# Row scores in two row tiles of the array, with the denominators' sums moved

## The chip, the cores and the metric

The kernel runs on one core of one Trainium2 chip. The metric is the device time in microseconds (us) of one execution. Three runs of the kernel before were timed, and one execution was profiled.

## The reference, cut to what matters

One transformer layer: layer norm, an attention in which each of 16 query heads meets 8 value heads and a second softmax mixes the 8 results, a projection, a feed-forward with relu, then a second feed-forward with ternary weights and gelu. Batch 4, sequence 1024, width 128, head width HD = 8. What the change touches is the attention's score:

```
q = _lin(xn, Wq, bq).reshape(b, n, H, HD) / np.sqrt(HD).astype(np.float32)
k = _lin(xn, Wk, bk).reshape(b, n, H, HD)
score = jax.nn.softmax(jnp.einsum('bihd,bjhd->bhij', q, k), axis=-1)
v = _lin(xn, Wv, bv).reshape(b, n, R, HD)
out = jnp.einsum('bhij,bjrd->bihrd', score, v)
qv = _lin(xn, Wqv, bqv).reshape(b, n, H, 1, QK) / np.sqrt(QK).astype(np.float32)
qv = jnp.broadcast_to(qv, (b, n, H, R, QK))
comp = jnp.concatenate([qv, out], axis=-1) @ Ws.T + bs
comp = jax.nn.softmax(comp, axis=3)
out = (comp * out).sum(axis=3).reshape(b, n, DIM)
```

## The kernel before, in words

**Units, steps, groups.** A unit u is one (batch, head) pair; there are 64. Four units, the slots s = 0 to 3, make a group G, and there are 16 groups. A unit is worked through in eight steps t, each of 128 of the 1024 positions, so the loop has 512 steps. Four engines run the same plan `group(G, first, last, along)`, one function for each, and meet at semaphores. In the first eleven groups (`along`) the projections of later rows run in the gaps.

**Operands.** Queries and keys of a unit are 8 wide in f32. Each is split into three bf16 parts, high, mid and low, whose sum is the f32 value. The nine products of parts are one contraction over 72 rows (`PROD_ROWS`): `q_op` and `k_op` hold 72 rows of parts in the order that pairs each with each. Two more rows (`MAX_PARTS`) of `q_op` carry the row maximum in two bf16 pieces, against rows of -1 in `k_op`, so that column scores over 74 rows (`ROWS`) come out with the maximum already taken off. The parts are stored in DRAM (`store`, L300) and loaded repeated, one unit at a time (`load_scores`, L108: one transfer for the keys, three for the queries), by the SP queue, three units ahead.

**A step on TensorE.** First `col_scores` (L1155): keys of this step against all queries, 128 x 1024 in two banks, which ScalarE turns into `prob` by an exponential (L1280). Then `row_scores` (L1136) of a step twelve ahead (`LEAD`): queries of that step against all keys, into two banks `row_bank`, whose maxima VectorE takes (L1330). Then `values` (L1165) of the step before: `prob` against the 64 value columns, in f32. Each product has 64 weight columns (`COLUMN_TILES`), and two products stand beside each other on the two halves of the array's columns. An f32 product is two passes in the trace, a transpose in f32 one.

**Around the steps.** POOL adds the `prob` tiles in pairs (L1439) and by accumulating transfers (L1444), for the softmax's denominators; `denominators` (L1002) sums them over partitions with a one-hot f32 weight of 32 columns, twice a group for two units each, at steps (s, t) = (0, 6) and (2, 6), into `den_bank`. At (0, 6) of the next group ScalarE copies the bank to `denT`, and at (1, 6) `turn_den` (L1019) turns it by four transposes, right after `turn_out` (L1011), which turns each unit's output by four transposes at t = 6. VectorE adds the two halves of each sum and takes reciprocals (step "denominators" of `Mixing.step`), and works the second softmax off by a written plan (`PLAN`): logit sums, scaling, query part, maxima, shift, totals, normalizers, weights at (2, 6), outputs in slot 3. The logits lie in a PSUM bank of their own, `logit_bank`.

**The preparation** (`prepare`, L664 on) transposes the weights (L831: Wq, Wk; L832: Wv, which has 64 rows), projects the first ten row tiles, splits and stores them, and builds the first unit's operands on chip with a 0/1 matrix `pick` (L821). Ahead of the loop TensorE scores the rows of the first unit and of half of the second.

## Time and profile before

| what | us |
|---|---|
| median of 3 runs | 1216.78 |
| lowest and highest run | 1216.39, 1217.58 |
| span of the profiled execution, first to last instruction | 1215.6 |
| PE busy | 1171.3 (96%) |
| DVE busy | 954.5 (79%) |
| ACT busy | 756.3 (62%) |
| POOL busy | 953.5 (78%) |

The page gives the profiled execution's time as its span. PE is TensorE's matmuls and PEld its weight loads, which overlap them; DVE is VectorE, ACT ScalarE, POOL GpSimd, SP the queue of most transfers. The ends of matmuls are modelled: a record is longer than the time from one matmul to the next, so lengths of work on PE are best read from start to start. The granted clock of TensorE was 0.988 of full speed over the span. In the groups, `line engine op out<-in shapes xcount | busy us, mean ns of one | idle before it, and what ended that`.

### The profile page before, as it was taken

The page shows a single profiled execution, that of the slowest core. Times are in us where ns is not written, and L with a number is a line of the kernel's source. Part 1 is how long each engine was busy: PE and PEld are TensorE (multiplying, and loading weights), DVE is VectorE, ACT ScalarE, POOL GpSimd, SP SyncE. Part 2 cuts the span into 40 slices and gives each one's busy share as a digit, 9 for nine tenths or more (in the row PEclk, how much of TensorE's full clock was granted, in tenths as well). Part 3 has the DMA queues.
Part 4 walks back from the last instruction along what each step waited for, and adds up shares of the span by engine and source line. Part 5 has one row for each costly group of instructions (what it writes and reads, how often), then busy time and mean ns, then how long its engine had stood idle before and what let it go on. Part 6 is the DMA issues. An engine that isn't in the chain of part 4 may idle for free.

```text
span 1215.6 us, 27630 instructions
## 1 busy us (share of the span) xinstructions
PE 1171.3 (96%) x8021; PEld 542.5 (45%) x8021; DVE 954.5 (79%) x2139; ACT 756.3 (62%) x1461; POOL 953.5 (78%) x564
## 2 busy tenths in 40 slices
PE   4899999999999999999999999999999999997898
PEld 2244444444444444444444444444444444444675
DVE  7876787888888887878787888787888878768762
ACT  4166667666666767666666676666666666664453
POOL 4387898989898898989898989897988878883321
PEclk9699999999999999999999999999999999999999
DMA  5334444443444344434444443444443444330000
GB/s 131 102 68 104 97 93 103 95 105 79 109 97 110 86 100 92 98 86 96 101 91 106 95 105 80 111 99 97 97 97 85 92 95 96 68 71 8 18 26 26
DMA packets 55609, 106.84 MB, mean 88 GB/s; under 512 B 6132, under 2 KB 25044, under 8 KB 55572
## 3 DMA queue, kind: packets, MB, share of 16 engines
q0 software_dynamic: 18784, 67.70, 29.4%
q1 hardware_dynamic: 36006, 38.35, 9.9%
q10 hardware_dynamic: 782, 0.33, 0.1%
q8 instruction: 19, 0.31, 0.1%
q14 instruction: 18, 0.15, 0.0%
HBM read 22.21 MB, written 8.39 MB: 25 GB/s over the span
## 4 chain that ended last, share of the span: by engine, by line
PE 85%; DVE 7%; issue 2%; DMA 1%; DVEq 1%; POOL 1%; ACT 0%; POOLq 0%; ACTq 0%
PE out_bank L1165 33%; PE row_bank L1136 17%; PE col_bank L1155 17%; PE den_bank L1002 5%; DVE rowmax L1330 3%; PE down_bank L1589 2%; PE turn_bank L1011 2%; DVE att_all L391 2%; DMA q_op<-max_rows 1%; PE turn_bank L256 1%; PE mid_bank L1609 1%; DVE norm_normed L586 1%; PE out_bank L1579 1%; PE wide L1579 1%; PE den_bank L1019 1%
## 5 line engine op out<-in xcount | busy, mean ns | idle before, releaser
L1330 DVE TENSOR_REDUCE rowmax<-row_bank 128x1 f32<-128x512 f32 x1024 | 662.8, 685 | 181.8 <-PE row_bank L1136 177.7
L1280 ACT ACTIVATE prob<-col_bank 128x512 f32<-128x512 f32 x1024 | 554.6, 594 | 263.5 <-PE col_bank L1155 262.5
L1165 PE MATMUL out_bank<-prob,v_op 128*64 128x512 f32 x2048 | 534.8, 594 | 0.2 <-ACT prob L1280 0.2
L1439 POOL TENSOR_TENSOR addend<-prob 128x1024 f32<-128x1024 f32 x128 | 323.1, 2524 | 46.7 <-ACT prob L1280 46.7
L1439 POOL TENSOR_TENSOR quad<-prob 128x1024 f32<-128x1024 f32 x128 | 335.0, 2618 | 17.3 <-ACT prob L1280 17.2
L1136 PE MATMUL row_bank<-k_op,q_op 72*64 72x512 bf16 x2048 | 326.8, 387 | 7.1 <-DVE rowmax L1330 4.8
L1155 PE MATMUL col_bank<-q_op,k_op 74*64 74x512 bf16 x2048 | 317.1, 382 | 2.6 <-DMA q_op<-max_rows 1.6
L1155 PEld LDWEIGHTS col_bank<-q_op,k_op 74*64 74x64 bf16 x2048 | 117.9, 109 | 246.2 <-ACT prob L1280 206.5
L1136 PEld LDWEIGHTS row_bank<-k_op,q_op 72*64 72x64 bf16 x2048 | 122.4, 109 | 146.7 <-DVE rowmax L1330 55.1
L1165 PEld LDWEIGHTS out_bank<-prob,v_op 128*64 128x64 f32 x2048 | 153.1, 136 | 67.6 <-issue 8.2
L1444 POOL DMA_DIRECT2D quad<-addend x128 | 112.4, 878 | 77.5 <-POOL addend L1439 72.9
L405 POOL TENSOR_TENSOR product<-mix_in,rows 128x2048 f32<-128x2048 f32 x16 | 77.1, 4816 | 2.0 <-DVE att_all L391 2.0
L578 POOL TENSOR_TENSOR norm_rstd<-norm_moment,minus_half 128x4 f32<-128x4 f32 x16 | 16.6, 1039 | 71.2 <-DVE norm_moment L573 71.1
L391 DVE TENSOR_REDUCE att_all<-product 128x256 f32 (+2 forms) x76 | 70.9, 935 | 0.1
L413 POOL TENSOR_TENSOR product<-mix_in,logit 128x2048 f32<-128x2048 f32 x16 | 60.9, 3805 | 3.6 <-DVE logit L387 3.6
L1002 PE MATMUL den_bank<-quad,onehot 128*32 128x512 f32 x512 | 61.6, 598 | 0.0
L1028 ACT ACTIVATE outT<-out_bank 128x512 f32<-128x512 f32 x64 | 38.2, 598 | 33.1 <-PE out_bank L1165 33.1
L1011 PEld LDWEIGHTS turn_bank<-identf,outT 128*128 128x128 f32 x256 | 26.8, 140 | 52.4 <-issue 52.4
L1267 ACT ACTIVATE max_rows<-turn_bank 16x128 bf16<-16x128 f32 x64 | 17.1, 267 | 48.9 <-PE turn_bank L1146 30.8
L1011 PE MATMUL turn_bank<-identf,outT 128*128 128x128 f32 x256 | 42.0, 286 | 0.3 <-ACT outT L1028 0.3
L355 DVE TENSOR_REDUCE logit_bank<-product 128x32 f32<-128x256 f32 (+1 forms) x60 | 40.3, 672 | 0.0
L1033 ACT ACTIVATE mix_in<-turn_bank 128x512 f32 (+1 forms) x64 | 38.6, 603 | 0.3 <-PE turn_bank L1011 0.3
(207 smaller groups left out, 809.8 us busy)
## 6 DMA issues: line engine op xcount, KB each, us to landing
quad<-addend POOLq DMA_DIRECT2D x128, 512.0 KB, 5.7
k_op<-k_parts SPq DMA_DIRECT2D x63, 144.0 KB
q_op<-q_parts SPq DMA_DIRECT2D x189, 48.0 KB
v_op<-v_all SPq DMA_DIRECT2D x32, 256.0 KB, 5.8
q_parts<-along_parts SPq DMA_DIRECT2D x11, 192.0 KB, 2.1
k_parts<-along_parts SPq DMA_DIRECT2D x33, 64.0 KB, 2.1
out<-y_out SPq DMA_DIRECT2D x8, 256.0 KB, 2.3
q_op<-max_rows SPq DMA_DIRECT2D x64, 4.0 KB
```

The costliest lines, as they stand in the source:

```text
L391: last = self.nc.vector.tensor_reduce(self.res.att[:, ds(b * TB + first, end - first), ds(g * SLOTS * HD, SLOTS * HD)] .rearrange("p e (s ...
L405: pool.tensor_tensor(self.product[:, :, :, :].rearrange("p m r d -> p (m r) d"), self.values_of(G), again(self.res.rows[:, R_WS + QK:R_WS ...
L413: pool.tensor_tensor(self.product[:, :, :, :].rearrange("p m r d -> p (m r) d"), self.values_of(G), spread(self.logit[:, :, :].rearrange(" ...
L1002: last = self.nc.tensor.matmul(self.den_bank[q:q + 32, :], self.onehot[:, slot, :], self.halves(self.quad[:, QUAD_SET[slot], k, :])[:, :, ...
L1011: last = self.nc.tensor.transpose(self.turn_bank[:, c * P:(c + 1) * P], self.outT[:, c * P:(c + 1) * P], self.res.identf[:, :])
L1136: last = nc.tensor.matmul(row_bank[h][c * VW:(c + 1) * VW, :], q_op[slot][0:PROD_ROWS, t * P + c * VW:t * P + (c + 1) * VW], k_op[slot][0: ...
L1155: last = nc.tensor.matmul(col_bank[h][c * VW:(c + 1) * VW, :], k_op[slot][0:ROWS, t * P + c * VW:t * P + (c + 1) * VW], q_op[slot][0:ROWS, ...
L1165: last = nc.tensor.matmul(out_bank[ih * VW:(ih + 1) * VW, :], v_op[slot // 2][:, t, :], outs.halves(prob[:, t, :])[:, :, ih, :], start=(t ...
L1280: nc.scalar.activation(prob[:, t, h * HALF:(h + 1) * HALF], col_bank[h][:, :], ACT.Exp).then_inc(exp_done, 1)
L1330: nc.vector.tensor_reduce(rowmax[:, parity, t, h:h + 1], row_bank[h][:, :], AX.X, ALU.max).then_inc(max_done, 1)
L1439: pool.tensor_tensor(dst, prob[:, 2 * k, :], prob[:, 2 * k + 1, :], ALU.add).then_inc(pair_done, 1)
L1444: pool.dma_start(quad[:, QUAD_SET[slot], k, :], addend[:, k, :], accum_op=ALU.add).then_inc(quad_in[k], DMA)
```

## The change

- The operands have eight blocks of 8 rows in rows 0 to 63 and seven in rows 64 to 119, with the two rows of the maximum behind them (122 rows in all). The first six blocks of both row tiles hold the six larger products of parts; the blocks behind hold the smaller ones, with some key parts doubled. Rows 0 to 47, or 64 to 111, alone give the row scores; all 122 rows give twice the column scores, and the exponential takes them times 0.5 (the rows against the maximum hold -2).
- `row_scores` is two matmuls of 48 rows and 128 weight columns, one from each row tile, one for each half of the keys. Three banks: the first half always in bank 0, the second in bank 1 or 2 by turns; both wait for the first maximum of the step before.
- The logits move into `den_bank`. `turn_den` becomes four f32 products with `denT` as weights and an 8-column 0/1 matrix `den_pick`, which adds the halves, so VectorE's reduction goes; it moves from (1, 6) to (1, 1). The denominators of slots 0 and 1 move from (2, 6) to (2, 7), behind a wait for the group's weights.
- A unit is loaded by five transfers in place of four. The parts are kept in eight slots, POOL doubles two of them (`double`), and a pair of row tiles is stored by seven transfers in place of four. The preparation builds `pick` by 13 POOL instructions in place of six.

```
+K_BLOCKS = ("mid", "high", "mid", "high", "high", "low", "twice low", "twice mid")
+Q_BLOCKS = ("high", "mid", "mid", "low", "high", "high", "mid", "low")
+LARGE_ROWS = 6 * HD
+ROW_TILES = (slice(0, LARGE_ROWS), slice(P // 2, P // 2 + LARGE_ROWS))
+PROD_ROWS = P // 2 + 7 * HD
...
     def load_scores(self, sp, u, slot):
...
+        def rows(op, first, source, begin, end):
+            sp.dma_start(op[first:first + (end - begin) * HD, :],
+                         source[begin:end, ds(u, 1)].rearrange("b u d s -> b (u d) s")).then_inc(
+                             self.operands_in[slot], DMA)
+
+        rows(self.k_op[slot], 0, self.k_parts, 0, 8)
+        rows(self.k_op[slot], P // 2, self.k_parts, 0, 7)
+        rows(self.q_op[slot], 0, self.q_parts, 0, 8)
+        rows(self.q_op[slot], P // 2, self.q_parts, 0, 6)
+        rows(self.q_op[slot], P // 2 + LARGE_ROWS, self.q_parts, 7, 8)
...
+    def double(self, engine, n):
+
+        engine.wait_ge(self.part_ready[2], n + 1)
+        parts = self.parts[self.at(n)]
+        engine.tensor_tensor(parts[:, 6:8, :], parts[:, 5:2:-2, :], parts[:, 5:2:-2, :],
+                             ALU.add).then_inc(self.doubled, 1)
...
         if what == "denominators":
             dve.wait_ge(self.den_turned, G + 1)
-            sums = self.den_bank[:, :].rearrange("p (e k s) -> p e s k", k=2, s=32)[:, :, 0:SLOTS, :]
-            self.nc.vector.tensor_reduce(self.den[:, :, :], sums, AX.X, ALU.add).then_inc(self.den_ready, 1)
-            dve.wait_ge(self.den_ready, G + 1)
-            self.nc.vector.reciprocal(flat(self.rden), flat(self.den)).then_inc(self.rden_ready, 1)
+            self.nc.vector.reciprocal(flat(self.rden), self.den_sums).then_inc(self.rden_ready, 1)
...
         pe.wait_ge(self.denT_ready, G + 1)
         for c in range(TB // 2):
-            last = self.nc.tensor.transpose(self.den_bank[:, c * P:(c + 1) * P], self.denT[:, c * P:(c + 1) * P],
-                                            self.res.identf[:, :])
+            first = DEN_COLS.start + c * 2 * SLOTS
+            last = self.nc.tensor.matmul(self.den_bank[:, first:first + 2 * SLOTS], self.denT[:, c * P:(c + 1) * P],
+                                         self.den_pick[:, :], start=True, stop=True)
...
             def row_scores(v, slot, t, known_free):
...
-                for h in range(2):
-                    if not known_free:
-                        pe.wait_ge(max_done, 2 * TB * v + 2 * t + h - 1)
-                    for c in range(2):
-                        last = nc.tensor.matmul(row_bank[h][c * VW:(c + 1) * VW, :],
-                                                q_op[slot][0:PROD_ROWS, t * P + c * VW:t * P + (c + 1) * VW],
-                                                k_op[slot][0:PROD_ROWS, h * HALF:(h + 1) * HALF],
-                                                start=True, stop=True)
-                    last.then_inc(row_scored, 1)
+                if not known_free:
+                    pe.wait_ge(max_done, 2 * TB * v + 2 * t - 1)
+                for h, e in enumerate(ROW_TILES):
+                    nc.tensor.matmul(row_bank[h * (1 + t % 2)][:, :], q_op[slot][e, t * P:(t + 1) * P],
+                                     k_op[slot][e, h * HALF:(h + 1) * HALF],
+                                     start=True, stop=True).then_inc(row_scored, 1)
...
-                            if s == 2 and not first:
-                                pe.wait_ge(mix.den_ready, G)
-                            if s % 2 == 0:
+                            if s == 0:
                                 outs.denominators(pe, u - 2, (s - 2) % SLOTS)
                                 outs.denominators(pe, u - 1, sp_)
...
-                            if s == 1 and not first:
-                                outs.turn_den(pe, G - 1)
+                        if (s, t) == (1, 1) and not first:
+                            outs.turn_den(pe, G - 1)
+                        if (s, t) == (2, 7):
+                            if not first:
+                                pe.wait_ge(mix.weight_ready, G)
+                            outs.denominators(pe, u - 2, 0)
+                            outs.denominators(pe, u - 1, 1)
...
                             nc.scalar.activation(prob[:, t, h * HALF:(h + 1) * HALF], col_bank[h][:, :],
-                                                 ACT.Exp).then_inc(exp_done, 1)
+                                                 ACT.Exp, scale=0.5).then_inc(exp_done, 1)
```

## Rows read from the trace of the kernel before

**Rows 1.** Windows: one group's stretch, busy us (and instructions) by engine, clock, DMA share.
```profile
core 0: us, PE busy (x) PEld busy (x) DVE busy (x) ACT busy (x) POOL busy (x), PEclk, DMA share, GB/s
590.00:655.20 65.20, 65.01 (x459) 28.18 (x458) 53.75 (x117) 44.02 (x88) 58.32 (x35) 1.00 0.44 97
```
**Rows 2.** The chain of waits that ended last: share of the span by line.
```profile
PE out_bank L1165 33%; PE row_bank L1136 17%; PE col_bank L1155 17%; PE den_bank L1002 5%; DVE rowmax L1330 3%; PE down_bank L1589 2%; PE turn_bank L1011 2%; DVE att_all L391 2%; DMA q_op<-max_rows 1%; PE turn_bank L256 1%; PE mid_bank L1609 1%; DVE norm_normed L586 1%; PE out_bank L1579 1%; PE wide L1579 1%; PE den_bank L1019 1%
```
**Rows 3.** Groups of instructions by line, whole span.
```profile
L1330 DVE TENSOR_REDUCE rowmax<-row_bank 128x1 f32<-128x512 f32 x1024 | 662.8, 685 | 181.8 <-PE row_bank L1136 177.7
L1165 PE MATMUL out_bank<-prob,v_op 128*64 128x512 f32 x2048 | 534.8, 594 | 0.2 <-ACT prob L1280 0.2
L1136 PE MATMUL row_bank<-k_op,q_op 72*64 72x512 bf16 x2048 | 326.8, 387 | 7.1 <-DVE rowmax L1330 4.8
```
**Rows 4.** Timeline of PE, an undisturbed step: start us, length us, then line and form.
```profile
607.39 0.60 PE L1155 MATMUL col_bank<-q_op,k_op 74*64 74x512 bf16 x4
607.82 0.60 PE L1136 MATMUL row_bank<-k_op,q_op 72*64 72x512 bf16 x4
608.26 1.03 PE L1165 MATMUL out_bank<-prob,v_op 128*64 128x512 f32 x4
609.12 0.60 PE L1155 MATMUL col_bank<-q_op,k_op 74*64 74x512 bf16 x4
```
**Rows 5.** Timeline of PE around transposes: values ahead, row scores behind.
```profile
597.90 1.06 PE L1165 MATMUL out_bank<-prob,v_op 128*64 128x512 f32 x4
...
599.71 0.60 PE L1136 MATMUL row_bank<-k_op,q_op 72*64 72x512 bf16 x4
...
603.61 1.08 PE L1165 MATMUL out_bank<-prob,v_op 128*64 128x512 f32 x4
...
606.09 0.60 PE L1136 MATMUL row_bank<-k_op,q_op 72*64 72x512 bf16 x4
...
636.61 1.07 PE L1165 MATMUL out_bank<-prob,v_op 128*64 128x512 f32 x4
...
638.66 0.60 PE L1136 MATMUL row_bank<-k_op,q_op 72*64 72x512 bf16 x4
```
**Rows 6.** Timeline of PEld: the weight load for the two transposes, and its idle time.
```profile
598.89 0.20 PEld L247 LDWEIGHTS turn_bank<-identf,along_z 128*128 128x128 f32 x2 [0.81 <-issue]
```
**Rows 7.** Timeline of the preparation: Wq, Wk and Wv transposed.
```profile
10.11 0.47 PE L831 MATMUL prep<-identf,wq_n 128*128 128x128 f32 x1
10.17 0.22 PEld L831 LDWEIGHTS prep<-identf,wk_n 128*128 128x128 f32 x1
...
10.37 0.42 PE L831 MATMUL prep<-identf,wk_n 128*128 128x128 f32 x1
...
10.72 0.18 PEld L832 LDWEIGHTS prep<-identf,wv_n 64*128 64x128 f32 x1 [0.33 <-issue]
```
**Rows 8.** Eight f32 passes behind transposes (timeline), and the mean of such a pass (groups).
```profile
20.66 1.08 PE L256 MATMUL prep<-first_xnT,qkvT 128*64 128x256 f32 x8
...
L256 PE MATMUL turn_bank<-along_xnT,qkvT 128*64 128x256 f32 x88 | 11.3, 378 | 0.0
```
**Rows 9.** Timeline of the preparation: eight short f32 passes with 128 weight columns.
```profile
27.52 1.05 PE L852 MATMUL prep<-sel,wqv_n 128*128 128x4 f32 x8
```
**Rows 10.** Timeline where VectorE's output step stands between the maxima.
```profile
637.86 2.04 DVE L391 TENSOR_REDUCE att_all<-product 128x1024 f32 x1
...
639.96 0.60 PE L1155 MATMUL col_bank<-q_op,k_op 74*64 74x512 bf16 x4
...
641.39 1.03 PE L1165 MATMUL out_bank<-prob,v_op 128*64 128x512 f32 x4
```
**Rows 11.** Timeline at step (2, 6): the values, and VectorE's weights.
```profile
619.60 1.08 PE L1165 MATMUL out_bank<-prob,v_op 128*64 128x512 f32 x4
...
621.93 0.42 DVE L387 TENSOR_TENSOR logit<-logit_bank,total 128x256 f32<-128x256 f32 x1
```
**Rows 12.** DMA issues: count, KB of one.
```profile
k_op<-k_parts SPq DMA_DIRECT2D x63, 144.0 KB
q_op<-q_parts SPq DMA_DIRECT2D x189, 48.0 KB
```

160 lines of the change are left out of this document (97 added, 63 removed).

## The prediction

> **What bounds the kernel now.** I read the busy times of one group first: in 65.2 us TensorE is busy for 65.0, POOL for 58.3, VectorE for 53.8 [rows 1]. A busy TensorE is not yet a bound one, so the chain of waits came second: of the chain that ended last, 33% is the value products, 17% the row scores and 17% the column scores, all TensorE [rows 2]. Third, the timeline of TensorE in an undisturbed step: column scores start at 607.39, row scores at 607.82, value products at 608.26, the next column scores at 609.12 [rows 4]. A step is 1.73 us: 0.435 for the four column passes, 0.435 for the four row passes, 0.86 for the value products, without a gap. Two matmuls on the two halves of the columns run side by side, so four matmuls are two pairs, and a pair costs 0.217. VectorE's two maxima of a step take 2 x 0.685 = 1.37 [rows 3]. So TensorE sets the step, and what the change is worth is read from how long TensorE takes for a step.
>
> **The row scores: what is saved.** L1136 has 2048 matmuls [rows 3], four to a step, 512 steps; 12 of these run ahead of the loop, where VectorE's maxima set the pace, and 500 inside it. With 48 rows in each of two row tiles, two matmuls with 128 output columns do the work of four with 64. If they run side by side as the column tiles do, one pair stays: 0.217 saved in a step, 108 us in 500.
>
> **The row scores: what is added.** All three jobs of a step now use the array in one shape, 128 rows by 64 columns. Afterwards the row scores use it as two tiles of 64 rows by 128 columns, and the column scores ahead and the value products behind still as 128 by 64. So every step leaves the shape once and comes back once. The trace has such round trips. Values start at 597.90, two transposes (128 by 128) follow, and the row scores behind the next column scores start at 599.71: 1.81 us, where 0.86 + 0.435 is normal [rows 4, 5]. The excess is 0.515. A transpose costs 0.108: the excursion with eight of them, 603.61 to 606.09, is 2.48, the one with four, 636.61 to 638.66, is 2.05, and 0.43 / 4 is 0.108 [rows 5]. So the two transposes explain 0.216 and 0.30 is left; in the excursion with four, 2.05 - 1.295 - 0.43 leaves 0.32. Work that stays in the shape shows no such gap.
>
> The weight loads show what this time is. The four value passes of 597.90 last 1.06 by the records; the last record is 0.594 long [rows 3], so it began at 598.37 and its pair was through at 598.80. The load for the transposes starts only at 598.89, after 0.81 idle put down to "issue" [rows 6]: 0.09 after the last pass, where loads inside a shape go ahead during the passes before. Behind it the first pass waits for its weights. So a change costs 0.093 of emptying and one uncovered load.
>
> Would rows of 64 behave like this? One place has that very tile: in the preparation three weight matrices are transposed in a row, Wq and Wk with 128 rows and Wv with 64 rows by 128 columns. The load for Wk starts at 10.17, 0.06 after Wq's pass was issued. The load for Wv starts at 10.72, 0.35 after Wk's pass at 10.37, though nothing stands between them in the code [rows 7]. A pass there takes 0.26 from start to start less the 0.06 of load, 0.20; so 0.15 of emptying, in a stretch where a pass takes twice what it takes in the loop. Going to 64 rows empties the array too.
>
> The uncovered loads: in, 128 columns of bf16; the nearest row is the 0.06 of 128 columns above [rows 7]. Back, 64 columns of f32: a run of eight passes entered from transposes lasts 1.08 [rows 8], where three steps of 0.217 and one record of 0.378 make 1.03: 0.05. Both ends: no load at all and both tiles' loads one behind the other (0.06 more). I take 2 x 0.093 + 0.06 + 0.05 = 0.296 for a step, beside the measured 0.30 and 0.32. Minus the 0.217 saved: 0.079 lost in a step, 39 us in 500 (range: 0.02 to 0.14 in a step, 10 to 70 us).
>
> The Trainium skill, TensorEngine Tiling (Array Packing), section Key Properties, says that changing the tiling mode, as against the tile, drains TensorE. By that alone two drains come with every step; the trace agrees, with its 0.09 at each change of shape. The same page's Theoretical Speedup gives 2x for a dimension of at most 64, which by itself would make the sum the gain of 108 us.
>
> **The denominators.** Today the turn of the sums (four transposes, 0.43) stands directly behind the turn of the outputs, in the same shape. Afterwards it stands alone at step (1, 1), between value products and column scores: a round trip of its own, 0.30, and four f32 products with 128-column weights, each in two passes. The nearest row is the eight passes of 128x4 in the preparation, 1.05 us with the tail of the last record [rows 9], 0.13 apiece at most; transposes, with weights as wide, take 0.108. I take 0.9 for the eight. So 1.2 instead of 0.43, +0.77 in 15 groups: 11.6 us. The sums of slots 0 and 1 move from step (2, 6), where they shared changes of shape with the turn of the outputs (three in all), to (2, 7) (two and two): one more change, 0.15 x 16 = 2.4 us. Together 14, between 7 (passes at half that price) and 16. The new wait there is for the weights of VectorE, with the four column passes of the next unit queued behind it. The weights end at 622.35; without the sums in front, TensorE has the values from 619.60 behind it at 620.46 [rows 11], the turn of the outputs (0.30 + 0.43) at 621.2 and the next step (1.81) at 623.0. So the wait is covered by about 0.6; uncovered it would cost as much, 10 us in all, and I take 0.
>
> **What goes back.** TensorE now loses time where VectorE falls behind: a 2.04 us reduction at 637.86 makes the row scores of the next step late, and values follow the column scores after 1.43 (639.96 to 641.39) where 0.87 is normal: 0.56 [rows 10]. With the third bank both row matmuls wait only for the first maximum of the step before, 0.68 earlier, and steps are longer. This goes, about once a group, with some tenths beside it: -10 us (0 to -13).
>
> **Covered or small.** A unit's loads grow from 144 + 3 x 48 = 288 KB [rows 12] to 240 rows of 2 KB, 480 KB, in five transfers; they are issued at the start of a unit and needed a unit and a half later, 1.5 x 65.2 / 4 = 24 us [rows 1]. The maxima's small transfer goes out some five steps behind them; if it came late, that would be the next wait (taken 0, at most 3). Stores and the doubling on POOL run beside a longer step. The column scores contract over 122 rows in place of 74, with the same columns streamed: value passes with 128 rows also need 0.215 a pair, so 0. The factor 0.5 sits in an activation that runs anyway: 0. VectorE loses a small reduction: 0, it waits for TensorE. The preparation has 13 copies for six, five more doublings and seven stores for four per pair: +1 (0 to 3).
>
> **The sum.** 39 + 14 - 10 + 1 = +44 on the profiled span of 1215.6, 1259.6; the median of the runs, 1216.78, lies 1.2 over the span, so 1260.
>
> **The rivals.** (a) The loads into the row tiles cost next to nothing (0.06 less in a step): 0.019 lost, 10 + 14 - 10 + 1 = +15, 1232. For it: no row loads 128 columns of bf16, so none excludes it; against: the row of 128 columns that there is shows 0.06 [rows 7]. The Trainium skill, TensorE: Matmul & The Clock Gate, section Weight-path perf modes, has a fast weight load for 128 columns that are not f32, which column tiling excludes; the new row scores would be the first here to meet it, and no run so far shows it. (b) The two tiles' loads run one after the other: 0.06 more, 1260 + 30 = 1290. (c) The change of shape costs nothing between row tiles and column tiles: 108 saved, 15 for denominators and preparation, so 1217 - 108 + 15 = 1124, and POOL's 58.3 [rows 1] in a group of then 59 holds it near 1130. This is the faster side; it decides if emptying and loading together stay below 0.217. For it speaks only that no row goes from 64-column tiles to 64-row tiles and back; against it [rows 5 to 7]. A half of it, only one direction free, gives 0.217 - 0.15 = 0.067 saved, 33: 1217 - 33 + 15 - 10 = 1189. (d) The row matmuls don't run side by side, so the change doesn't do what it says: 0.217 more in a step, 1260 + 108 = 1368. Against it: the column tiles do.
>
> **How the numbers follow.** Forecast (1240 to 1280) 0.60; (a) 0.15; (b) 0.06; (c) 0.12 and its half 0.03; (d) 0.04. The range 1224 to 1292 holds the forecast, (a) and (b), 0.81. About 0.2% is what a measurement of this kernel can tell from no change. Faster: 0.15; slower: the rest but for the lowest tail of (a), 0.83; no change 0.02.
>
> **What would show it.** Right: steps of about 1.81 between column scores; the load for the row scores starting some 0.09 behind the last column pass and put down to issue; row pair 0.217 long; a similar gap ahead of the values; the turn of the sums at (1, 1) taking about 1.2; VectorE's waits for row scores longer. Wrong: loads for row scores begun during the column passes and a step near 1.51 (c); a first row pass that starts at once behind its load (a); row matmuls 0.21 apart (d); or TensorE idle ahead of column scores for the maxima's transfer.

## The result, and the profile after

The kernel after takes 1255.4 us, the median of 4 runs (1254.9 to 1256.7), beside 1216.6 for the kernel before, also the median of 4 (1214.3 to 1217.6): a ratio of 1.032, with a 95% interval of 1.031 to 1.033. The profiled execution has a span of 1252.8 us in place of 1215.6, 37.2 more. The forecast was 1260. The sign came out, and so did the emptying of the array at each change of shape. The term of the row scores came out at less than half its size, and two others much larger than forecast; these misses cancelled in part.

Where the 37.2 us lie can be read from the first and the last column scores of the loop, in the timelines of both traces:

| stretch | before | after | difference |
|---|---|---|---|
| start to the first column scores | 52.74 | 61.10 | +8.35 |
| first to last column scores (511 steps) | 1032.9 | 1062.0 | +29.1 |
| last column scores to the end | 129.95 | 129.68 | -0.27 |

The page after, part 1, and the chain that ended last, its shares by line; these answer to [rows 2]:

```profile
PE 1191.0 (95%) x7061; PEld 426.8 (34%) x7061; DVE 955.6 (76%) x2125; ACT 757.0 (60%) x1461; POOL 976.3 (78%) x592
...
PE out_bank L1203 38%; PE col_bank L1193 18%; PE row_bank L1176 13%; DMA q_op<-max_rows 6%; PE den_bank L1044 4%; PE down_bank L1637 2%; PE turn_bank L1053 2%; PE den_bank L1062 1%; PE turn_bank L271 1%; PE mid_bank L1657 1%; DVE norm_normed L607 1%; DVE rowmax L1370 1%; PE out_bank L1627 1%; PE wide L1627 1%; PE ff_turn_bank L561 1%
```

A window of 66.40 us, which is the time from group to group where no maxima are late, with [rows 1] (65.23 from group to group); it has the same granted clock, POOL is 1.0 busier, and one wait of 0.25 for the maxima falls into it:

```profile
634.97:701.37 66.40, 66.13 (x398) 21.09 (x396) 53.07 (x116) 43.79 (x87) 59.30 (x36) 1.00 0.51 116
```

TensorE still bounds the loop. Three shares moved: the row scores' fell from 17% to 13%, the value products' rose from 33% to 38%, and the maxima's transfer, 1% before, is 6%.

Timeline of PE, an undisturbed step; it answers to [rows 4]:

```profile
605.00 0.60 PE L1193 MATMUL col_bank<-q_op,k_op 122*64 122x512 bf16 x4
605.54 0.39 PE L1176 MATMUL row_bank<-k_op,q_op 48*128 48x512 bf16 x2
605.86 1.08 PE L1203 MATMUL out_bank<-prob,v_op 128*64 128x512 f32 x4
606.77 0.60 PE L1193 MATMUL col_bank<-q_op,k_op 122*64 122x512 bf16 x4
```

A step is 1.77 from start to start, 1.73 before (the mean of undisturbed steps is 1.765). Column scores to row scores take 0.54 where 0.435 streams, row scores to values 0.32 where 0.217 streams, values to column scores 0.91 where 0.86 was normal. So the row scores did lose one pair, and the step pays 0.105 + 0.10 + 0.05, 0.25 in all, for it. The two row matmuls start 3 ns apart.

The weight loads of the same step (PEld; other lines left out). The first begins 0.095 behind the end of the column scores' streaming (605.00 + 0.435), where the forecast had 0.093, and the row matmul starts only 0.01 behind the load's start:

```profile
605.53 0.10 PEld L1176 LDWEIGHTS row_bank<-k_op,q_op 48*128 48x128 bf16 x2 [0.41 <-DVE rowmax L1370]
605.86 0.20 PEld L1203 LDWEIGHTS out_bank<-prob,v_op 128*64 128x64 f32 x4 [0.23 <-issue]
```

Groups of the whole span, weight loads (PEld) and row scores; with [rows 3]:

```profile
L1176 PE MATMUL row_bank<-k_op,q_op 48*128 48x512 bf16 x1024 | 202.6, 392 | 19.1 <-DVE rowmax L1370 10.4 <-PEq L688 8.6
L1193 PEld LDWEIGHTS col_bank<-q_op,k_op 122*64 122x64 bf16 x2048 | 112.2, 110 | 253.1 <-ACT prob L1320 203.9 <-issue 42.4 <-DMA q_op<-max_rows 4.3
L1203 PEld LDWEIGHTS out_bank<-prob,v_op 128*64 128x64 f32 x2048 | 103.9, 135 | 117.5 <-issue 114.6 <-ACT prob L1320 1.3
L1176 PEld LDWEIGHTS row_bank<-k_op,q_op 48*128 48x128 bf16 x1024 | 49.1, 93 | 230.9 <-DVE rowmax L1370 131.8 <-issue 99.1
```

The loads for the values now wait 114.6 us for "issue", 0.23 in each of 498 steps, where it was 8.2 us in 28 steps before: the sign of a change of shape, since loads inside a shape go ahead. A load of 128 columns over 48 rows lasts 93 ns; one of 64 columns over 122 rows, 110.

Timeline of PE at step (1, 1), where the turn of the sums now stands alone:

```profile
617.35 1.08 PE L1203 MATMUL out_bank<-prob,v_op 128*64 128x512 f32 x4
618.36 1.06 PE L1062 MATMUL den_bank<-den_pick,denT 128*128 128x8 f32 x8
619.35 0.62 PE L1193 MATMUL col_bank<-q_op,k_op 122*64 122x512 bf16 x4
```

Values to column scores take 2.00 instead of 0.91: 1.09 for the turn with its round trip. And the stall of [rows 10] is gone; the same reduction of VectorE, and TensorE's step beside it (timeline, lines of other engines left out):

```profile
594.70 2.03 DVE L412 TENSOR_REDUCE att_all<-product 128x1024 f32 x1
...
594.99 0.62 PE L1193 MATMUL col_bank<-q_op,k_op 122*64 122x512 bf16 x4
...
595.54 0.39 PE L1176 MATMUL row_bank<-k_op,q_op 48*128 48x512 bf16 x2
...
595.86 0.65 PE L1203 MATMUL out_bank<-prob,v_op 128*64 128x512 f32 x2
```

Values follow the column scores after 0.87, the undisturbed 0.54 + 0.32, where they were 0.56 late.

TensorE's waits (what it waited for: us in total, times, longest) name what the forecast took for nothing; before, this line was 1.6 us in 3 times:

```profile
PE col_bank L1193 <- DMA q_op<-max_rows: 8.0, 14, 1.3
```

### The profile page after: what moved, and what is told of

It is laid out like the page before. It is cut to its first block, busy times and chain, and to the rows that moved or that the text cites. A ratio compares the mean times of both kernels' runs of the same rounds, so it can differ in the third digit from the quotient of the medians.

```text
span 1252.8 us, 25663 instructions
## 1 busy us (share of the span) xinstructions
PE 1191.0 (95%) x7061; PEld 426.8 (34%) x7061; DVE 955.6 (76%) x2125; ACT 757.0 (60%) x1461; POOL 976.3 (78%) x592
## 4 chain that ended last, share of the span: by engine, by line
PE 84%; DMA 6%; DVE 4%; issue 1%; ACT 1%; POOL 1%; DVEq 0%; ACTq 0%; POOLq 0%
PE out_bank L1203 38%; PE col_bank L1193 18%; PE row_bank L1176 13%; DMA q_op<-max_rows 6%; PE den_bank L1044 4%; PE down_bank L1637 2%; PE turn_bank L1053 2%; PE den_bank L1062 1%; PE turn_bank L271 1%; PE mid_bank L1657 1%; DVE norm_normed L607 1%; DVE rowmax L1370 1%; PE out_bank L1627 1%; PE wide L1627 1%; PE ff_turn_bank L561 1%
## 5 line engine op out<-in xcount | busy, mean ns | idle before, releaser
L1203 PE MATMUL out_bank<-prob,v_op 128*64 128x512 f32 x2048 | 552.6, 617 | 0.4 <-ACT prob L1320 0.2
L1485 POOL TENSOR_TENSOR addend<-prob 128x1024 f32<-128x1024 f32 x128 | 316.2, 2470 | 47.7 <-ACT prob L1320 46.6
L1193 PE MATMUL col_bank<-q_op,k_op 122*64 122x512 bf16 x2048 | 316.9, 383 | 9.1 <-DMA q_op<-max_rows 8.0
L1176 PE MATMUL row_bank<-k_op,q_op 48*128 48x512 bf16 x1024 | 202.6, 392 | 19.1 <-DVE rowmax L1370 10.4
L1193 PEld LDWEIGHTS col_bank<-q_op,k_op 122*64 122x64 bf16 x2048 | 112.2, 110 | 253.1 <-ACT prob L1320 203.9
L1490 POOL DMA_DIRECT2D quad<-addend x128 | 112.5, 879 | 77.6 <-POOL addend L1485 73.0
L1203 PEld LDWEIGHTS out_bank<-prob,v_op 128*64 128x64 f32 x2048 | 103.9, 135 | 117.5 <-issue 114.6
L1176 PEld LDWEIGHTS row_bank<-k_op,q_op 48*128 48x128 bf16 x1024 | 49.1, 93 | 230.9 <-DVE rowmax L1370 131.8
L376 DVE TENSOR_REDUCE den_bank<-product 128x32 f32<-128x256 f32 (+1 forms) x60 | 41.0, 684 | 0.0
```

Of the source, the lines that this page charges most:

```text
L1176: nc.tensor.matmul(row_bank[h * (1 + t % 2)][:, :], q_op[slot][e, t * P:(t + 1) * P], k_op[slot][e, h * HALF:(h + 1) * HALF], start=True, ...
L1193: last = nc.tensor.matmul(col_bank[h][c * VW:(c + 1) * VW, :], k_op[slot][0:ROWS, t * P + c * VW:t * P + (c + 1) * VW], q_op[slot][0:ROWS, ...
L1203: last = nc.tensor.matmul(out_bank[ih * VW:(ih + 1) * VW, :], v_op[slot // 2][:, t, :], outs.halves(prob[:, t, :])[:, :, ih, :], start=(t ...
L1485: pool.tensor_tensor(dst, prob[:, 2 * k, :], prob[:, 2 * k + 1, :], ALU.add).then_inc(pair_done, 1)
L1490: pool.dma_start(quad[:, QUAD_SET[slot], k, :], addend[:, k, :], accum_op=ALU.add).then_inc(quad_in[k], DMA)
```

## The step: does the change of shape cost what the sum says?

**Row scores back in column tiles.** The kernel after, with nothing else undone; the rows against the maximum hold -1 in place of -2, as the maxima now come out doubled:

```
-                for h, e in enumerate(ROW_TILES):
-                    nc.tensor.matmul(row_bank[h * (1 + t % 2)][:, :], q_op[slot][e, t * P:(t + 1) * P], ...
+                for h in range(2):
+                    for c in range(2):
+                        last = nc.tensor.matmul(row_bank[h * (1 + t % 2)][c * VW:(c + 1) * VW, :],
+                                                q_op[slot][0:PROD_ROWS, t * P + c * VW:t * P + (c + 1) * VW], ...
```

> The changed kernel with its row scores back in column tiles: four matmuls of 120 rows by 64 columns for two of 48 by 128 (the maxima come out doubled, so the rows against them hold -1); all else as changed. Theory M (a step loses because the array changes its shape twice, 0.03 more than the saved pair): the step between column scores goes from 1.765 back to 1.73, 500 x 0.035 = 17 us less, 1238 us; the rest (preparation +8, turn of the sums, late maxima) stays, so it is still about 21 slower than the kernel before. Rival (the step is longer for another reason: 122 rows, three banks, the wait for one maximum): the step stays at 1.765 and the time at 1255.

Measured: 1246.8 (ratio 1.025, 1.022 to 1.028). Timeline of PE, one step:

```profile
600.54 0.63 PE L1196 MATMUL col_bank<-q_op,k_op 122*64 122x512 bf16 x4
600.98 0.63 PE L1177 MATMUL row_bank<-k_op,q_op 120*64 120x512 bf16 x4
601.41 1.06 PE L1206 MATMUL out_bank<-prob,v_op 128*64 128x512 f32 x4
602.27 0.63 PE L1196 MATMUL col_bank<-q_op,k_op 122*64 122x512 bf16 x4
```

The step is 1.73 again, to the hundredth that of before: the row tiles cost 0.035 to 0.04 a step, whatever the rows contracted (122 and 120 instead of 74 and 72 change nothing). But the whole fell by 9, not by 17: TensorE's waits for the maxima grew from 8.0 us to 14.5, and the loop began 1.1 later. So the maxima were a cause of their own.

**Row tiles of 64 columns.** The same row scores as four matmuls of 48 rows by 64 columns:

```
+                    for c in range(2):
+                        last = nc.tensor.matmul(row_bank[h * (1 + t % 2)][c * VW:(c + 1) * VW, :],
+                                                q_op[slot][e, t * P + c * VW:t * P + (c + 1) * VW], ...
```

> Row scores in four tiles of 64 rows by 64 columns (same rows, half the columns each, all four at once), all else as changed. Theory M with a fast load that only 128 columns outside column tiling get: the load ahead of the row pass goes from 0.012 to about 0.025 although it is half as wide, step 1.778, 1255 + 6 = 1261. Rival (the load is short because the rows are few, or by its width): 0.012 or less, 1252 to 1255. If four tiles don't run at once: a pair more in each step, 1255 + 108 = 1363.

Measured: 1263.3 (ratio 1.0385, 1.037 to 1.040). Its groups of the row scores:

```profile
L1177 PE MATMUL row_bank<-k_op,q_op 48*64 48x512 bf16 x2048 | 213.2, 406 | 20.0 <-DVE rowmax L1373 11.3 <-PEq L688 8.7
L1177 PEld LDWEIGHTS row_bank<-k_op,q_op 48*64 48x64 bf16 x2048 | 58.4, 103 | 231.0 <-issue 231.0
```

The changes of shape are the same, the columns streamed too, and four tiles run at once; only the weights are narrower, and their load takes 103 ns, longer than the 93 for twice the columns. The step is 1.784, 0.02 more, and all of it lies between row scores and values: 0.340 in place of 0.320, while the other two intervals of the step stay within 0.002. Two things changed there, the load and the issue of four matmuls in place of two; no run separates them. Nor does this step tell how the 0.10 behind the streaming is shared between the load and the emptying. The kernel with both scores in row tiles, further down, does: 0.01 and 0.09. The Trainium skill, TensorE: Matmul & The Clock Gate, section Weight-path perf modes, has weights of 128 columns that are not f32 read faster; these two kernels agree with it, 93 ns against 103 for half the columns.

## The late maxima

The column scores of a unit wait for the 4-KB transfer that brings its maxima into `q_op`. First suspicion: SP's queue.

**The maxima from ScalarE's queue.** `put_max` moves from SP to ScalarE, directly behind `take_rows`:

```
+                            put_max(u + 1, (s + 1) % SLOTS, (s + 1) % 2)      # in ScalarE's group, t == 5
```

> The maxima's transfer of each unit but the first issued from ScalarE's queue, behind the activation that makes its rows, in place of SP's queue; all else as changed. Theory Q (it comes late in some units because it stands in SP's queue behind a unit's 480 KB): the waits of the column scores for it go, 8 to 11 us less, 1245 to 1248. Rival (all queues share the same transfer engines, and these are full): the waits stay, 1255, or more where ScalarE's issue (0.7 us, 63 times) holds up an exponential: up to 1270.

Measured: 1251.5 (ratio 1.028, 1.0265 to 1.030); waits 4.1 us in 10 times. Half of it, so SP's queue is not all: at slot 0 the groups that prepare rows are now all in time, at slot 1 the maxima are still late, by up to 1.4.

**The loads behind the maxima.** In SP's `group`:

```
+                    if not (last and s == SLOTS - 1):
+                        put_max(u + 1, (s + 1) % SLOTS, (s + 1) % 2)
                     if not (last and s >= 1):
...
-                    if not (last and s == SLOTS - 1):
-                        put_max(u + 1, (s + 1) % SLOTS, (s + 1) % 2)
```

> The kernel after with one change of order on SP's queue: within a unit the maxima's transfer is issued ahead of the loads for the unit three ahead, not behind them. Theory Q (the maxima come late because their small transfer lies behind the unit's loads, issued just ahead of it in the same queue and on the same DMA engines): the column scores' 8.0 us of waits for the maxima fall to 1 or 2, the loop from 1062.0 to about 1055, the whole to 1247 to 1249. Rival V (late because the DMA engines are busier on the whole, whatever the order): waits stay at 6 to 9 us and the whole within 1253 to 1257. Rival W (loads issued five steps later come too late for the row scores twelve steps ahead): waits of the row scores for their operands appear and the whole goes above 1260.

Measured: 1265.7 (ratio 1.037, 1.033 to 1.042); the four runs spread from 1255.2 to 1273.7, and the profile, of the slowest, has 18.0 us of these waits. The theory of the queue fell with that at slot 0, where in nine groups the column scores now start 5.8 behind the maxima's issue. At slot 1 all are in time, so there the loads ahead had a part.

What these traces then showed, set side by side, is another order. POOL's accumulating transfer of 512 KB (L1490) goes out at nearly the same time as the maxima's. Two places of the kernel after, 67 us apart, in its timeline (other lines left out). First in time, then late:

```profile
526.11 0.73 SPq L1132 DMA_DIRECT2D q_op<-max_rows  x1
526.11 0.87 POOL L1490 DMA_DIRECT2D quad<-addend  x1 [0.58 <-POOL addend L1485]
...
529.85 0.60 PE L1193 MATMUL col_bank<-q_op,k_op 122*64 122x512 bf16 x4
```

```profile
593.02 0.88 POOL L1490 DMA_DIRECT2D quad<-addend  x1 [0.58 <-POOL addend L1485]
593.03 0.73 SPq L1132 DMA_DIRECT2D q_op<-max_rows  x1
...
597.87 0.41 PE L1193 MATMUL col_bank<-q_op,k_op 122*64 122x512 bf16 x2 [0.93 <-DMA q_op<-max_rows]
```

In the place in which POOL is 0.01 us ahead, the column scores start 4.84 behind the maxima's issue; in the other 3.74, when they want to. For slots 0 and 2 (issue of POOL's transfer less issue of the maxima's, and from the maxima's issue to the column scores, us):

| kernel | POOL's first | maxima first |
|---|---|---|
| before | -0.45: 4.32, -0.41: 4.36 | +0.16: 3.67, +1.9: 4.02 |
| after | -0.73: 4.08, -0.46: 4.30, -0.11: 4.64, -0.01: 4.83 | +0.01: 3.74, +0.57: 3.66 |
| row scores in column tiles | -0.55: 4.26, -0.32: 4.39, -0.24: 4.46 | +0.20: 3.67, +1.25: 3.59 |

Every late one of the table has POOL's transfer in front, and its column scores start 4.7 to 4.85 us behind that transfer's issue. The landing of POOL's transfer, which the trace has, says it better: in every late place of the kernel after the column scores start 0.05 to 0.30 behind it. An issue that is 0.01 ahead does not decide by itself. With the maxima on ScalarE's queue, five places with POOL 0.01 ahead were in time; with the loads behind the maxima, four with POOL 0.01 behind were late, and started 0.32 to 0.35 behind the landing of POOL's transfer, which took 5.5 there. In the kernel before, the maxima of slot 0 went out 0.15 to 0.20 ahead in 9 of 15 groups; in the kernel after, the two issues lie within 0.01 in ten of these places, and four of the ten are late. At slot 1 POOL's transfer went out 1.27 ahead of the maxima before; after, it is 0.5 ahead in the six groups in which slot 0 was in time, and all six are late (5.8 to 7.0 where 5.51 is wanted); POOL's transfer takes 6.0 to 7.3 to land there, 4.5 to 4.7 in the late places of slots 0 and 2. The doubling, 1.04 us of POOL just ahead, would explain the shift; it was not tried alone.

**POOL's transfer behind the maxima.** A semaphore that SP raises behind the maxima's issue; POOL waits for it ahead of its first accumulation in slots 0, 1 and 3:

```
+                if behind:
+                    pool.wait_ge(max_put, u + 2).then_inc(mix.stood, 1)
                 pool.wait_ge(pair_done, TB // 2 * u + 2 * k + 2).then_inc(mix.stood, 1)
                 pool.dma_start(quad[:, QUAD_SET[slot], k, :], addend[:, k, :], accum_op=ALU.add)...
```

> The kernel after, in which POOL's first accumulating transfer of a unit (512 KB, slots 0, 1 and 3) waits until SP has issued the maxima's transfer of that unit. Theory A (the maxima come late because this big transfer, issued within a microsecond of theirs, is at times the first of the two: in all profiles so far the maxima were in time at the even slots wherever the big transfer was issued later than theirs, and came some 4.8 us behind its issue wherever it was earlier): the column scores' 8.0 us of waits for the maxima fall to 1 or less, the loop from 1062.0 to about 1054, the whole to 1246 to 1249. Rival W (POOL, held up to 2 us three times a group, becomes late itself, and the exponentials wait for its sums): the waits move to the exponentials and the whole stays at 1254 or above. Rival V (the order of these two transfers has nothing to do with it; a busier DMA as a whole has): waits of 6 us or more stay.

Measured: 1287.2 (ratio 1.058, 1.056 to 1.060). TensorE has no wait for the maxima left, at any slot; in groups 12 to 14, which prepare no later rows, a group fell from 65.0 to 64.7. But two other lines of the waits came instead:

```profile
ACT y_all L206 <- POOL along_shift L247: 51.9, 11, 5.0
...
PE col_bank L1195 <- ACT prob L1322: 27.8, 11, 3.6
```

POOL, which now waits 107 us for SP, is late with the next rows' shift; ScalarE waits for that (12.8 us in the kernel after), its exponentials queue behind it, and TensorE waits for them. So the maxima are late when POOL's transfer is ahead of them and still under way, and the wait is a wrong cure; a sharper test changes the order without a wait.

**POOL's transfer earlier.** POOL subtracts the high parts (1.45 us) behind the accumulation instead of ahead of it, and SP issues the loop's stores behind the maxima of slot 0:

```
-                        if along and s == 3 and k in (0, 2):
-                            project.rest(pool, G, k // 2)
+                        if along and s == 3 and k in (1, 2):
+                            project.rest(pool, G, k - 1)
...
+                    if s == 0 and stores:
+                        project.store(sp, G - 1, G - 1 + PAIRS_BEFORE, True, True, project.stored)
-                if along:
-                    project.store(sp, G, G + PAIRS_BEFORE, True, True, project.stored)
```

> The kernel after, with no wait added and two changes of order: in slot 3 of the groups that prepare later rows, POOL subtracts the high parts (1.45 us) behind the first accumulating transfer instead of ahead of it, so that this is issued 1.45 us earlier; and SP issues the loop's stores behind the maxima of slot 0 instead of ahead of that unit's loads. Theory A (the maxima are late when the big transfer is issued just ahead of them, and then come some 4.8 us behind its issue): at slot 0 the transfer is now issued 1.4 us ahead of the maxima, which come 3.4 us behind their own issue, in time for the 3.7 at which the column scores want them; of the 8.0 us of waits 1 to 2 are left, the loop takes 1054 to 1056 in place of 1062, the whole 1247 to 1250. Rival V (order has nothing to do with it): 6 us or more stay, the whole at 1254 or above.

Measured: 1244.9 (ratio 1.024, 1.0225 to 1.025), 10 less than the kernel after and 2 below what was expected, and

```profile
PEld col_bank L1194 <- DMA q_op<-max_rows: 1.6, 3, 1.0
...
PE col_bank L1194 <- DMA q_op<-max_rows: 0.4, 2, 0.2
```

At slot 0 POOL's transfer goes out 1.1 ahead in the groups that prepare rows, and the column scores start at 3.74, undelayed; in the others, 0.7 ahead, at 4.0 to 4.1, as the table says. At slot 1 POOL is still 0.5 ahead and yet all are in time (5.51): its transfer now lands 4.65 to 4.73 behind its issue, where it took 6.0 to 7.3 just behind SP's loads, which the stores had held up. So at slot 1 the maxima were late by the transfer and the loads together. The two orders were changed at once; neither was tried alone. The loop takes 1052.05, 10.0 less: 7.6 are the wait of these lines (8.0 to 0.4), the rest is not traced to a line.

## The start

**`den_pick` behind the first maxima.** In the kernel after, VectorE's first maximum starts 2.9 us behind the first row scores (0.5 before). The trace shows why, an addition of 128x4 beside POOL's (timeline):

```profile
42.54 2.87 POOL L1519 TENSOR_TENSOR y_all<-y_all,rows 128x1280 f32<-128x1280 f32 x1 [6.13 <-POOLq L688]
...
43.05 2.38 DVE L1455 TENSOR_TENSOR den_pick<-identf 128x4 f32<-128x4 f32 x1
...
45.43 2.66 DVE L1370 TENSOR_REDUCE rowmax<-row_bank 128x1 f32<-128x512 f32 x4
```

So it was moved behind all maxima ahead of the loop (VectorE's program; the two additions themselves are unchanged):

```
             for t in range(LEAD - TB):
                 for h in range(2):
                     row_max(1, 1, t, h)
+            for ih in range(2):
+                last = nc.vector.tensor_tensor(outs.den_pick[:, ih * SLOTS:(ih + 1) * SLOTS], ...
```

> The two small VectorE additions that make den_pick moved from ahead of the first maxima to behind the maxima ahead of the loop; all else as changed. Theory P (the second addition stands 2.3 us beside POOL's long addition, and the first maximum waits behind it): the first maximum starts 2.2 earlier, so does the loop, 1253. Rival (the first maxima wait for something else that late, or the time is lost again before the loop): 1255.

Measured: 1255.7 (ratio 1.032, 1.0305 to 1.0335). The first maximum starts at 43.09, and both additions take 0.22 together, with no POOL beside them. But the column scores wait for a semaphore that now comes last, 1.52 us to 60.37, and the loop is 1.6 longer than in the kernel after. Of that, late maxima explain 0.5 (waits of 8.5); the rest stays open.

**The stores of two pairs later.** SP's 20 early stores run to 41.2, where the 12 of before ended at 33.5:

```profile
33.71 2.75 SPq L321 DMA_DIRECT2D q_parts<-first_parts  x2
36.51 2.37 SPq L321 DMA_DIRECT2D k_parts<-first_parts  x2
38.92 2.25 SPq L321 DMA_DIRECT2D q_parts<-first_parts  x3
41.28 0.57 SPq L122 DMA_DIRECT2D v_op<-v_all  x1
42.80 1.66 SPq L110 DMA_DIRECT2D k_op<-k_parts  x2
```

The edit:

```
-            for n in range(PAIRS_BEFORE - 1):
+            for n in range(PAIRS_BEFORE - 3):
                 project.store(sp, n, n, True, False, project.stored)
...
+            for n in range(PAIRS_BEFORE - 3, PAIRS_BEFORE - 1):
+                firsts.project.store(sp, n, n, True, False, firsts.project.stored)
             firsts.wait_first(sp)
```

> The kernel after, with SP's stores of the third and fourth pair of row tiles moved out of the preparation into the stage behind it, ahead of the loads of the second unit. Theory P1 (the first row scores start 6.8 us later than in the kernel before because the preparation ends only when SP has issued its twenty stores, one after the other): they start near 37 in place of 42.5, the first column scores near 55.5 in place of 61.1, and the whole falls by 5 to 6, to 1250. Rival P2 (the second unit's operands, whose stores and loads are now later against the row scores, hold the row scores of that unit, or the lead is lost by the value columns of the start): the first row scores start early but the first column scores stay near 60 to 61, and the whole stays within 1254 to 1257.

Measured: 1255.2 (ratio 1.031, 1.029 to 1.033). The row scores start 2.6 earlier (39.95); what ends the preparation now is POOL, whose tenth store is out at 36.3 and whose queue takes 3.6 more. But SP has the ten stores still to issue, and the first maxima's transfer waits in its queue until 58.12; the first column scores come at 62.06:

```profile
62.06 0.64 PE L1195 MATMUL col_bank<-q_op,k_op 122*64 122x512 bf16 x2 [3.52 <-DMA q_op<-max_rows]
```

**The stores shared by three queues.** ScalarE issues nine, POOL six, SP 15; `den_pick` stands behind the first unit's maxima:

```
+            project.store(act, 3, 3, True, False, firsts.third_stored)
+            project.store(act, 3, 3, False, True, firsts.third_stored)
+            project.store(act, 4, 4, False, True, firsts.last_k_stored)
```

> The kernel after, with the first stores shared out: ScalarE's queue, idle by then, issues the seven stores of the fourth pair and the late ones of the fifth, SP the early ones of the first three pairs, POOL the late ones of these; and VectorE builds den_pick behind the maxima of the first unit instead of ahead of them. Theory P (the preparation ends late because SP issues 20 stores and POOL 10, half a microsecond to a microsecond each, one behind the other, and POOL's queue needs another 2.5 to 3.5 us behind its last one; and the first maximum waits 2.3 us for den_pick, whose addition stands still beside POOL's): first row scores at 37 to 38 in place of 42.5, first maximum half a microsecond later, first column scores at 53 to 55 in place of 61.1, the whole at 1247 to 1249. Rival D (the transfers themselves, rows of 512 bytes, are the limit, not their issue): first row scores stay above 40 or the second unit's operands come late, and the whole falls by 3 at most.

Measured: 1250.3 (ratio 1.028, 1.0265 to 1.030). First row scores at 41.23, first maximum 0.6 behind them, first column scores at 57.53: 3.6 earlier, of 7 expected. ScalarE's queue is the last to end:

```profile
33.31 5.00 ACTq L321 DMA_DIRECT2D q_parts<-first_parts  x4
38.35 0.79 ACTq L321 DMA_DIRECT2D k_parts<-first_parts  x1
```

A store costs it 0.5 to 2.1 us to issue, 0.97 on average, where half to one was expected. That the preparation ends with the queue whose stores are out last is shown three times: the row scores start 1.4 us behind the end of SP's last issue, 3.6 behind POOL's, 0.5 behind ScalarE's. At POOL, then, the issue is not all of it. And the issue itself gets slow in this stage: the ten stores that the run before this one moved behind it took SP 0.38 to 0.49 each there, and 0.49 to 1.45 in the kernel after. Whether that comes from 512-byte rows on busy DMA engines, no run here separates.

## What the row tiles can do

If a step pays 0.25 for a round trip, it should take both kinds of scores along. Built on the kernel before, the column scores sit in the lower row tile and the row scores in the upper one. To fit, both keep only the six larger of the nine products of parts; mid by low, low by mid and low by low are left out, so this kernel and the two behind it compute less than the kernels before and after:

```
+                        for h in range(2):
+                            col_score(u, s, t, not before and t == 0, h)
+                            if ahead:
+                                row_score(u - s + av, sv, tv, False, h)
```

> Built on the kernel before. Only the six larger products of parts are kept, for both kinds of scores; mid by low, low by mid and low by low are left out. Column scores sit in the row tile of rows 0 to 63 (48 rows and the two of the maximum), row scores in the row tile of rows 64 to 111, and each column matmul is followed by a row matmul in the other tile, so that the two run side by side; the shape of the array changes once per step in each direction, as in the kernel after, but two pairs of passes go instead of one. Theory M (a change of shape costs its emptying, 0.092, and a load that is partly covered, so that what it costs in a step is fixed and what it earns is the pairs saved): a step saves 0.434 and pays some 0.24 to 0.27, so it takes about 1.54 on TensorE; then POOL, 58.3 us busy in a group of the kernel before, is the bound, a group takes 60 to 62 us and the whole 1130 to 1190, about 1160. Rival L (steps are held by other things as soon as TensorE is quicker: the exponentials, the maxima with two banks, the transfer of the maxima): steps stay near 1.73 and the whole near 1215. Rival N (the two kinds of matmul, with different weights and different columns streamed, do not run side by side): 0.43 more in a step than theory M's, near 1.97 and 1330 in all.

Measured: 1201.3 (ratio 0.988, 0.984 to 0.991). Timeline of PE, one step:

```profile
608.08 0.39 PE L1150 MATMUL col_bank<-q_op,k_op 50*128 50x512 bf16 x1
608.09 0.39 PE L1130 MATMUL row_bank<-k_op,q_op 48*128 48x512 bf16 x1
608.31 0.38 PE L1150 MATMUL col_bank<-q_op,k_op 50*128 50x512 bf16 x1
608.31 0.38 PE L1130 MATMUL row_bank<-k_op,q_op 48*128 48x512 bf16 x1
608.62 1.08 PE L1158 MATMUL out_bank<-prob,v_op 128*64 128x512 f32 x4
609.63 0.39 PE L1150 MATMUL col_bank<-q_op,k_op 50*128 50x512 bf16 x1
```

The step is 1.55, theory M's 1.54, and different weights with different columns do run side by side. Its two pairs in the row tiles also separate load from emptying. In the undisturbed steps the second pair starts 0.226 behind the first, whose loads have only just begun: 0.009 more than the 0.217 that it streams. The values start 0.309 behind the second pair, 0.092 more. The next column scores start 1.01 behind the values, 0.15 more: the emptying again, and some 0.06 for the values' own loads (0.05 in the kernel after). The whole is 40 us above theory M's, and the waits say where: 27.8 us for the maxima, 10.6 for VectorE's maxima in two banks. So the orders were changed, POOL's by the wait of above in slots 1 and 3, and SP's:

```
+                            quads(u, s, k // 2, k == 1 and s % 2 == 1 and not (last and s == SLOTS - 1))
...
+                    if s == 0 and stores:
+                        project.store(sp, G - 1, G - 1 + PAIRS_BEFORE, True, range(PARTS), project.stored)
```

> The kernel with column and row scores in the two row tiles (the six larger products only, three left out), and two changes of order: POOL's first accumulating transfer in slots 1 and 3 waits for the issue of the maxima, and SP issues the loop's four stores behind the maxima of slot 0, no longer ahead of that unit's loads. Theory A: of the 27.8 us of waits for the maxima most go, and the whole falls from 1201 to 1175 to 1182. Rival B (POOL or the two row banks are the bound by then): waits for VectorE's maxima and for the exponentials take their place, and the whole stays at 1190 or above.

Measured: 1184.1 (ratio 0.974, 0.972 to 0.9755). The maxima's waits fell to 3.3 us, but 14.4 us of waits for the exponentials came, by way of POOL's shift. With the wait in slot 1 alone:

```
-                            quads(u, s, k // 2, k == 1 and s % 2 == 1 and not (last and s == SLOTS - 1))
+                            quads(u, s, k // 2, k == 1 and s == 1)
```

> The kernel with both scores in the row tiles, six products and the stores behind the maxima of slot 0, but with POOL's accumulating transfer waiting for the maxima in slot 1 of a group alone, no longer in slot 3. Theory W (in slots 3 and 0 POOL is late already, its transfer follows the maxima by itself, and every wait there only makes the normalization of the next rows, and through it the exponentials, late): ScalarE's 35.9 us of waits for POOL's shift fall to about 20, TensorE's 14.4 us of waits for exponentials to 3 to 5, a group from 63.3 to about 62, the whole from 1184 to 1168 to 1176. Rival A2 (the wait in slot 3 is what keeps the maxima of slot 0 in time): waits for the maxima come back, 1 us a group, and the whole stays at 1182 or above.

Measured: 1182.2 (ratio 0.973, 0.971 to 0.974), not told apart from the run before by their intervals, and above what theory W wanted: ScalarE's wait for the shift fell only from 35.9 to 30.4, TensorE's for the exponentials to 9.4, and 1.7 us of late maxima came back. One group's window:

```profile
590.00:653.31 63.31, 61.86 (x336) 17.50 (x334) 54.09 (x119) 44.75 (x89) 58.09 (x35) 1.00 0.49 109
```

By its records TensorE is still busy for 61.9 of 63.3, but of the chain that ended last 23% is POOL's by now, and 42% TensorE's, where it was 84% in the kernel after. Which of the two holds a group at 63 and not at 60 stays open. These last three kernels are faster than both the kernel before and the kernel after, and the last one is the fastest here; as they leave out three products, they don't show what the kernel after could reach with all nine.

## Why the prediction was right or wrong, by its own steps

| term | predicted | measured | from |
|---|---|---|---|
| row scores | +39 | +17.5 | 0.035 in each of 500 steps |
| denominators | +14 | +11 | 0.64 x 15 at (1, 1) and (1, 6), 0.10 x 16 at (2, 6) and (2, 7) |
| stalls that go | -10 | -10 | a group is 1.17 longer (66.40 less 65.23); 1.12 + 0.64 + 0.10 of the lines above would make 1.86, so 0.69 x 15 went; most of it in step (0, 0), 2.29 before and 1.81 after |
| preparation | +1 (0 to 3) | +8.35 | first column scores |
| maxima's transfer | 0 (at most 3) | +10 | the loop with the two orders changed; 7.6 are waits of the line |
| sum | +44 | +37 | 1252.8 less 1215.6 |

*The change of shape* was right in kind: emptying at both changes, two uncovered loads, a pair saved, and the row loads 0.095 behind the last column pass. *The load into the row tiles* is the step that failed in size: 0.06 from f32 weights of 128 rows in [rows 7], where these, bf16 over 48 rows, show 0.01 (0.009 in the kernel with both scores in row tiles). That alone takes 25 us from the 39 by its own working (0.05 x 500); the emptying, 0.105 and not 0.093 ahead of the row scores, gives some back. Rival (a) named this load, and its sign came: a first row pass at once behind its load, and a step of 1.77 in place of 1.81. Its 10 us for this term are nearer to the 17.5 than the forecast's 39, so in this term the rival given 0.15 was the better one; its time, 1232, lacked the last two terms of the table, as the forecast did. That [rows 7] is the only row with that tile's shape did not make it near: dtype and rows were other ones.

*The denominators* came out at 1.09 instead of 1.2 for the turn; the wait for the weights cost nothing, as said. *The stalls* went as [rows 10] had it. *The column scores over 122 rows* cost nothing, as the column tiles showed.

*The preparation* failed: copies, doublings and 15 further transfers got +1 together, worked out from no row. The transfers have a price each in the issuing queue, in the kernel after 0.4 to 1.45 us in SP's (0.85 on average) and 0.8 in POOL's, and the stage ends with the last. `den_pick`, four columns wide, had no term at all and cost 2.3. Of the 8.35, 6.8 are the late first row scores and 2.3 are `den_pick`; 0.8 comes back behind them.

*The maxima* failed: the forecast looked at the loads, five steps ahead, where the neighbour is POOL's accumulation. It did name this wait as the next one and TensorE's idling ahead of the column scores as its sign; the price was bounded by nothing from a row. That POOL's doubling runs beside a longer step holds for its time, but it may be what moved POOL's transfer at slot 1; that is argued, not shown.

So the forecast's nearness is in part luck: 24 us too much in two terms, 17 too little in two others. Rivals (b), (c) and (d) fall with the step's timeline: no second load in a row, both directions paid, matmuls side by side. The sum of (c) also leaves out the 10 us of stalls that its own half takes off; with them it is 1114, not 1124.

## What to carry to other kernels

A change of the array's shape has a price per round trip, here 0.25 us with one job in it and with two, so count what a round trip carries: with one job in it, it lost 0.035 a step; with two, it won 0.18. Before a step is made longer or shorter, look in the trace for small transfers that go out just ahead of large ones: an order kept by 0.16 us is one that the change can turn. And price each added transfer in the queue that issues it, above all in a stage that ends when its last one is out.

## What the runs showed of the hardware

- Where a 4-KB transfer on SP's queue went out 0.01 to 0.73 us behind POOL's 512 KB and was late, at slots 0 and 2, what waited for it started 4.7 to 4.85 us behind the issue of the 512 KB, in the kernel after 0.05 to 0.30 behind their landing. The Trainium skill, DMA: Bandwidth & Descriptors, section Queues, rings and completion order, says that a transfer's semaphore lands only after every earlier write of the same DMA engine, across its queues; these places agree, though no run here tells that from packets taking turns.
- Weights of 128 bf16 columns over 48 rows load in 93 ns, 64 columns over 48 rows in 103 and over 122 rows in 110. Of the load of 128 columns, 0.009 us shows in a step, beside 0.09 to 0.105 of emptying.
- VectorE's addition of two 128x4 operands stood for 2.38 us beside an addition of POOL, where two took 0.22 alone.
- In two row tiles, matmuls with different weights and different moving data start 3 to 4 ns apart in most steps of the kernel with both scores in row tiles.
